# The kept tile of a selective scan's output: summed by accumulating transposes, its skip term put into PSUM first

## What was changed

The scaled tile `kept` is no longer multiplied by the identity as one product of 512 columns. Each of its four blocks of 128 channels is transposed, and the transposes accumulate in the kept bank, so that the bank holds the sum with the channels on the partitions. Ahead of the first step of a unit four products of `skip_diag` and `u_act` put the tile's skip term there; `skip` therefore leaves tile 0 out. At the unit's end `keep_out` copies the bank instead of adding it to y, `turn_y` turns only tiles 1 to 3, and the gating of VectorE is split in two operations: tile 0 from the copy and the other three tiles from PSUM. The buffer `u_act` of the next unit waits for the first add-up too, `turn_y` no longer waits for `keep_out`, and the planner's durations and dependences are changed to match; the constants of the planner are moved, not changed.

```diff
...
@@ -141,7 +140,7 @@
 
 
     LATER = {"ffn_out", "h_turn", "x_turn", "h_step", "x_step", "project_out", "accumulate", "softplus", "keep_resid",
-             "keep_out", "turn_y", "feed", "gate_up", "skip", "delta_u", "h_turn_rest", "down", "scan", "project_x"}
+             "keep_out", "turn_y", "feed", "keep", "gate_up", "skip", "delta_u", "h_turn_rest", "down", "scan", "project_x"}
 
 
     for part, ns, lag in ((("gate", 0), 550, 4200), (("gate", 1), 1100, 3600), ((0,), 550, 5500), (("up", 0), 550, 7000),
@@ -283,7 +282,8 @@
             for j in range(1, TAPS):
                 step("DVE", 663, "tap", u, d, j, after=[("ACT", "project_in", u, d)])
             step("ACT", 520, "tanh_u", u, d, after=[("DVE", "tap", u, d, TAPS - 1)] + [("DVE", "act_u", u, d - 2)])
-            step("DVE", 600, "act_u", u, d, after=[("ACT", "tanh_u", u, d), product(u - 1), ("ACT", "skip", u - 1, ND - 1)])
+            step("DVE", 600, "act_u", u, d, after=[("ACT", "tanh_u", u, d), product(u - 1), ("ACT", "skip", u - 1, ND - 1),
+                                                   ("PE", "keep", NS * (u - 1), KEPT[0])])
         use("project_x", u, parts=[(870, [("DVE", "act_u", u, d)]) for d in range(ND)], readers=[("ACT", 530)],
             bank=next_bank())
         step("SP", 100, "b_out", u, after=[("ACT", "project_x", u)], lag=2500)
@@ -319,7 +319,7 @@
         if u == 0:
             banks[:] = [MIX_BANK, *TURNED]
         for d in range(ND):
-            use("skip", u, d, parts=[(940, [])], readers=[("ACT", 480)], bank=next_bank())
+            use("skip", u, d, parts=[(700, [])], readers=[("ACT", 400)], bank=next_bank())
 
     sp = lambda u, k: ("DVE" if u == 0 or k == 0 else "POOL", "softplus", u, k)
     product = lambda u, half=1: ("DVE", "delta_u", u, half) if u == 0 else ("POOL", "delta_u", u)
@@ -329,9 +329,9 @@
             use("project_z", u, d, parts=[(1712, [sp(u, 1)] * (u + 1 == NU))], readers=[("ACT", 500), ("DVE", 600)])
 
         def gated(d, bank=MIX_BANK):
-            use("turn_y", u, d, parts=[(450, [("DVE", "accumulate", NS * (u + 1) - 1, UK - 1), ("DVE", "keep_out", u),
+            use("turn_y", u, d, parts=[(340, [("DVE", "accumulate", NS * (u + 1) - 1, UK - 1), ("DVE", "keep_out", u),
                                               ("POOL", "keep_resid", min(u + 1, NU - 1))])],
-                readers=[("DVE", 600)], bank=bank)
+                readers=[("DVE", 750)], bank=bank)
 
         if u + 1 < NU:
             for d in range(ND):
@@ -378,7 +378,7 @@
                 step(reader(k), 570 if k in KEPT else 663, "accumulate", m, k,
                      after=[("PE", "turn_h", m, k), ("ACT", "skip", u, ND - 1)] + [("PE", "keep", m - 1, k)] * (k in KEPT))
                 if k in KEPT:
-                    step("PE", 896, "keep", m, k, after=[("ACT", "accumulate", m, k)] + [("DVE", "keep_out", u - 1)] * (n == 0))
+                    step("PE", 440 + 900 * (n == 0), "keep", m, k, after=[("ACT", "accumulate", m, k)] + [("DVE", "keep_out", u - 1)] * (n == 0))
         step("DVE", 660, "keep_out", u, after=[("PE", "keep", NS * (u + 1) - 1, KEPT[-1])])
 
     reader = lambda k: "ACT" if k in KEPT else "DVE"
@@ -1003,7 +1003,8 @@
 
                 def skip(u, d):
                     a.wait_ge(*filled("skip", u, d))
-                    A.activation(y[:, u % 2, :, d * P:(d + 1) * P], mix_bank("skip", u, d).rearrange("p (k d) -> p k d", d=P), ACT.Copy)\
+                    A.activation(y[:, u % 2, BY_VECTOR[0]:, d * P:(d + 1) * P],
+                                 mix_bank("skip", u, d)[:, BY_VECTOR[0] * P:].rearrange("p (k d) -> p k d", d=P), ACT.Copy)\
                         .then_inc(S["bank_free"], 1)
 
                 def decay_of(m, d):
@@ -1176,7 +1177,7 @@
                 def skip(u, d, _):
 
                     bank_is_free("skip", u, d)
-                    for k in range(UK):
+                    for k in BY_VECTOR:
                         last = T.matmul(mix_bank("skip", u, d)[:, k * P:(k + 1) * P], u_act[:, d, k * P:(k + 1) * P],
                                         skip_diag[:, d, :], start=True, stop=True)
                     last.then_inc(S["bank_full"], 1)
@@ -1202,8 +1203,16 @@
                     if n == 0 and u:
 
                         t.wait_ge(S["kept_out"], u)
-                    T.matmul(kept_bank, ident[:, :], kept[:, :], start=(n == 0), stop=(n == NS - 1))\
-                        .then_inc(S["kept_sum"], 1)
+                    if n == 0:
+
+                        for d in range(ND):
+                            T.matmul(kept_bank[:, d * P:(d + 1) * P], skip_diag[:, d, :], u_act[:, d, k * P:(k + 1) * P],
+                                     start=(d == 0), stop=False, skip_group_check=True)
+                    for d in range(ND):
+                        last = T.matmul(kept_bank[:, d * P:(d + 1) * P], kept[:, d * P:(d + 1) * P], ident[:, :],
+                                        start=False, stop=(n == NS - 1), is_transpose=True,
+                                        skip_group_check=True)
+                    last.then_inc(S["kept_sum"], 1)
 
                 def project_z(u, d, _):
                     bank_is_free("project_z", u, d)
@@ -1217,8 +1226,7 @@
                     if d == 0:
 
                         t.wait_ge(S["y_acc"], len(BY_VECTOR) * NS * (u + 1))
-                        t.wait_ge(S["kept_out"], u + 1)
-                    for k in range(UK):
+                    for k in BY_VECTOR:
                         last = T.transpose(mix_bank("turn_y", u, d)[:, k * P:(k + 1) * P], y[:, u % 2, k, d * P:(d + 1) * P], ident[:, :])
                     last.then_inc(S["bank_full"], 1)
 
@@ -1375,6 +1383,7 @@
 
                         v.wait_ge(S["du_done"], delta_no(u - 1))
                         v.wait_ge(*freed("skip", u - 1, ND - 1))
+                        v.wait_ge(S["kept_sum"], NS * (u - 1) + 1)
                     V.scalar_tensor_tensor(u_act[:, d, :], tanh_u_sb[:, d % 2, :], 1.0, conv[:, d, :],
                                            ALU.add, ALU.mult).then_inc(S["u_done"], 1)
 
@@ -1445,8 +1454,7 @@
                 def keep_out(u):
                     v.wait_ge(S["kept_sum"], NS * (u + 1))
                     for k in KEPT:
-                        V.tensor_tensor(y[:, u % 2, k, :], y[:, u % 2, k, :], kept_bank, ALU.add)\
-                            .then_inc(S["kept_out"], 1)
+                        V.tensor_copy(y[:, u % 2, k, :], kept_bank).then_inc(S["kept_out"], 1)
 
                 def project_z(u, d):
                     v.wait_ge(S["tanh_z_done"], ND * u + d + 1)
@@ -1460,7 +1468,14 @@
 
                     v.wait_ge(*freed("project_z", u, d))
                     v.wait_ge(*filled("turn_y", u, d))
-                    V.tensor_tensor(fused[:, d, :], z_of(u, d), mix_bank("turn_y", u, d), ALU.mult).then_inc(S["bank_free"], 1)
+                    if d == 0:
+                        v.wait_ge(S["kept_out"], len(KEPT) * (u + 1))
+                    for k in KEPT:
+                        V.tensor_tensor(fused[:, d, k * P:(k + 1) * P], z_of(u, d)[:, k * P:(k + 1) * P],
+                                        y[:, u % 2, k, d * P:(d + 1) * P], ALU.mult)
+                    of = slice(BY_VECTOR[0] * P, UT)
+                    V.tensor_tensor(fused[:, d, of], z_of(u, d)[:, of], mix_bank("turn_y", u, d)[:, of], ALU.mult)\
+                        .then_inc(S["bank_free"], 1)
 
                 def project_out(u, k2):
                     v.wait_ge(S["resid_done"], u + 1)
```

More of the change, by code:

```diff
@@ L58 @@
 ENGINES = ("SP", "POOL", "ACT", "PE", "DVE")
-PATIENCE_NS, ROUNDS = 40, 18
 CLOCK_WINDOW_NS, CLOCK_SHARE, PACES_BACK = 3413, 0.41, (1.1, 1.15, 1.2, 1.25, 1.3, 1.4)
@@ L81, in run @@
         return at
+PATIENCE_NS, ROUNDS = 40, 18
 HOP_NS = {("ACT", "ACT"): 50, ("ACT", "DVE"): 142, ("ACT", "PE"): 270, ("ACT", "POOL"): 218, ("ACT", "SP"): 145,
```

## The computation

```python
def scan_layer(x):                       # x: (16, 1024, 256), channels 512, 16 states
    xn = rmsnorm(x) * norm_w
    x_ssm, x_gate = split(xn @ w_in, 2)
    u = silu(causal_conv(x_ssm, conv_w) + conv_b)            # 4 taps
    dt_low, B, C = split(u @ w_x, [16, 32])
    delta = softplus(dt_low @ w_dt + 2 * b_dt)
    h = 0
    for t in range(1024):
        h = exp(delta[t] * A) * h + delta[t] * u[t] * B[t]   # per channel and state
        y[t] = sum_n(h[n] * C[t, n])
    y = y + u * D
    return (y * silu(x_gate)) @ w_out + x

def ffn(x):        # fp4(v): blocks of 16, scale max|v|/6, rounded to 8 levels and scaled back
    h = silu(fp4(x) @ fp4(w_gate).T) * (fp4(x) @ fp4(w_up).T)
    return fp4(h) @ fp4(w_down).T

x = x + 0.5 * ffn(layernorm(x))
x = x + scan_layer(layernorm(x))
x = x + 0.5 * ffn(layernorm(x))
```

## Baseline

| | before |
|---|---|
| time, median of 3 runs | 894.76 us (892.61 to 895.17) |
| the profiled execution: its time | 894.26 us |
| its span, slowest of 8 cores | 892.5 us (cores 888.2 to 892.5) |
| busy: VectorE, TensorE | 801.4 us (90%), 705.6 us (79%) |
| busy: ScalarE, GpSimd | 491.3 us (55%), 486.4 us (54%) |
| chain of waits, by engine | PE 33%, DVE 32%, issue 17%, ACT 12%, POOL 4% |
| chain, by line | scan L1419 11%, feed-forward L1259 10% and L1286 6%, weighted sum L1442 6%, state's transposes L1195 6%, add-up of the kept tile L1205 2% |
| granted TensorE clock, mean of a core | 0.898 to 0.904 of full speed |

### One profiled run, no edit

One profiled execution on the slowest core, in us unless ns is written; L12 is line 12 of the kernel. 1 busy time (PEld: TensorE's weight loads), 2 busy tenths in 40 slices (PEclk: granted clock), 3 DMA queues, 4 the chain that ended last, 5 costly groups with the idle time before them and its releaser, 6 DMA issues.

```text
span 892.5 us, 9728 instructions; the slowest of 8 cores (888.2 to 892.5 us)
## 1 busy us (share of the span) xinstructions
PE 705.6 (79%) x2900; PEld 439.9 (49%) x2900; DVE 801.4 (90%) x1051; ACT 491.3 (55%) x1018; POOL 486.4 (54%) x357
## 2 busy tenths in 40 slices
PE   0679998686679678886787797789598969889896
PEld 0356646444246455653355464436355645556664
DVE  6798878899999999998999999998999999999873
ACT  3736565873485455584586449657455445553331
POOL 2624313855367865585558956454985656560311
PEclk9999989798779789997999698898679988999998
DMA  8100010100000100000100110110001100100000
GB/s 260 10 0 2 0 38 0 48 24 25 25 24 12 37 24 24 25 25 24 38 24 12 36 36 25 30 26 24 30 25 41 30 25 30 36 7 7 12 13 19
DMA packets 20389, 25.65 MB, mean 29 GB/s; under 512 B 5536, under 2 KB 11552, under 8 KB 20336
## 3 DMA queue, kind: packets, MB, share of 16 engines
q1 hardware_dynamic: 20336, 25.02, 9.6%
HBM read 22.79 MB, written 2.23 MB: 28 GB/s over the span
## 4 chain that ended last, share of the span: by engine, by line
PE 33%; DVE 32%; issue 17%; ACT 12%; POOL 4%; DMA 1%; DVEq 0%; POOLq 0%; SPq 0%; ACTq 0%
DVE state L1419 11%; PE ps L1259 10%; PE ps L1286 6%; DVE y L1442 6%; PE ps L1195 6%; DVE conv L1365 3%; ACT ps L1018 2%; PE ps L1173 2%; PE ps L1205 2%; PE ps L1232 2%; POOL state L822 1%; ACT summed L915 1%; PE ps L1149 1%; PE ps L1271 1%; ACT kept L1040 1%
## 5 line engine op out<-in xcount | busy, mean ns | idle before, releaser
L822 POOL TENSOR_TENSOR state<-du,b_sb 128x1024 f32<-128x1024 f32 x128 | 306.1, 2413 | 175.4 <-PE ps L1195 163.8
L1419 DVE TENSOR_TENSOR_SCAN state<-ps,state 128x1024 f32<-128x1024 f32 x128 | 291.8, 2280 | 7.8 <-ACT ps L1018 7.4
L1195 PE MATMUL ps<-ident,state 128*128 128x128 f32 x1024 | 185.8, 311 | 99.2 <-DVE y L1442 74.6
L1195 PEld LDWEIGHTS ps<-ident,state 128*128 128x128 f32 x1024 | 132.8, 157 | 208.9 <-DVE y L1442 129.1
L1018 ACT ACTIVATE ps<-delta,a_neg 128x511 f32<-128x511 f32 x256 | 167.0, 682 | 119.4 <-DVE state L1419 117.9
L1259 PE MATMUL ps<-wgu,xqT 128*128 128x352 f32 x512 | 181.2, 482 | 12.3 <-ACT xqT L1055 6.6
L1442 DVE SCALAR_TENSOR_TENSOR y<-ps,csb,y 128x512 f32<-128x512 f32 x192 | 141.5, 737 | 22.8 <-PE ps L1195 22.3
L1259 PEld LDWEIGHTS ps<-wgu,xqT 128*128 128x128 f32 x512 | 93.9, 199 | 65.2 <-issue 27.5
L1286 PE MATMUL ps<-wd,hqT 128*128 128x256 f32 (+1 forms) x384 | 105.8, 412 | 6.9 <-ACT hqT L1093 6.8
L855 POOL TENSOR_TENSOR hq<-hq,h_scale 128x704 f32<-128x704 f32 x32 | 48.3, 1511 | 99.3 <-DVE hq L595 99.3
L1286 PEld LDWEIGHTS ps<-wd,hqT 128*128 128x128 f32 (+1 forms) x384 | 72.2, 201 | 36.3 <-issue 14.0
(11 more groups left out here) (149 smaller groups left out, 1007.7 us busy)
## 6 DMA issues: line engine op xcount, KB each, us to landing
b_sb<-b_rows SPq DMA_DIRECT2D x64, 256.0 KB, 3.1
tokens<-in_L_attn_x SPq DMA_DIRECT2D x4, 512.0 KB, 9.9
out<-tokens SPq DMA_DIRECT2D x16, 128.0 KB, 1.7
win<-in_L_attn_w_in SPq DMA_DIRECT2D x1, 1024.0 KB, 10.7
y<-in_L_ffn_w_down SPq DMA_DIRECT2D x1, 704.0 KB, 8.6
delta<-in_L_ffn_w_gate SPq DMA_DIRECT2D x1, 512.0 KB, 5.4
du<-in_L_ffn_w_up SPq DMA_DIRECT2D x1, 512.0 KB, 8.9
wout<-in_L_attn_w_out SPq DMA_DIRECT2D x1, 512.0 KB, 10.3
```

What stands on the lines that cost most here:

```text
L822: ins = G.tensor_tensor(state[:, m % NST, of, :], du[:, u % 2, of, :], b_sb[:, m % NB, :].unsqueeze(1).to_broadcast([P, ND // 2, UT]), ALU ...
L1195: last = T.transpose(bank(TURNED[k % len(TURNED)])[:, d * P:(d + 1) * P], state[:, m % NST, d, k * P:(k + 1) * P], ident[:, :])
L1419: V.tensor_tensor_scan(flat(state[:, m % NST, of, :]), flat(decay[:, at:at + ND // 2, :]), flat(state[:, m % NST, of, :]), 0.0, ALU.mult, ...
```

## Timing with the edit

The edit cost 2.1% of the run time.

The change made the kernel slower: 911.78 us (median) against 894.57 us, a ratio of 1.0210 (95% interval 1.0185 to 1.0235). The profiled execution took 911.42 us, its span on the slowest core was 909.6 us; the mean granted TensorE clock of a core fell from about 0.90 to about 0.865. Since single cores often ran at a lower clock than the other cores of the same kernel, a kernel is also given by its median core, the median span of the cores within 0.012 of its highest granted clock: 889 to 890 us at 0.90 before, 907.5 us at 0.865 after.

What follows compares the result with a forecast made beforehand. VectorE was taken to set the pace where the change acts, busy 93.8 of 100 us between 200 and 300 us. Terms: -7 us (add-up) + 2.5 us (gating) = about -4.5 us, giving 890 us, range 883 to 897 us.

Steps and rivals of the forecast that it cites:

- The term of the gating: VectorE's gating of tile 0: sixteen gatings split in two, each second operation about 0.16 us of fixed time, +2.5 us.
- The step on the order: All engines: their order is planned anew, which spreads the forecast time by some microseconds.
- The gain of the add-up: TensorE's add-up of the kept tile: about 35 us less work by transposes, mostly off the path, -7 us taken.
- The named way to the other side: TensorE's granted clock falls further with less work, slower feed-forward matmuls give back more than saved: 899 us; chance of slower 0.19.

## Review

### Why the prediction was wrong

It forecast 890 us from three terms: 7 us gained on the chain of waits by a shorter add-up, 2.5 us lost to a second gating operation, and a new order of all engines that spreads the time by some microseconds. It named a falling TensorE clock as the way to a slower kernel, 899 us. Measured were 911.8 us. The spans below are those of the median core, the median of a kernel's cores at its highest granted clock: 889 to 890 us before, 907.5 us after.

**The main cause is a wait of the new gating of tile 0: with its operand read from PSUM in place of SBUF, and all else as in the changed kernel, the span fell from 907.5 to 896.7 us.** That is 10.8 of the 18 us lost. (The gating then reads tile 1's bank, so that run leaves out tile 0's own values.) In the new order this rests on the core spans, as the ratios, 1.0210 and 1.0150 (1.0055 to 1.0244), overlap. With the new operations in the order of before, the same exchange took the span from 903.3 to 896.2 us and the ratio from 1.0224 (1.0160 to 1.0289) to 1.0074 (1.0032 to 1.0116), which is clear of noise.

**The other 6 to 7 us come from the new order and the new operations together, and the runs don't part them.** Without the gating's wait the new operations take 896 to 897 us in either order. The order of before was a better fit for its own operations than any other order that was tried for them, but why the new operations lose in it too stays open.

**The term of the gating was mis-sized.** It counted 2.5 us, the fixed time of sixteen second operations at 0.16 us. Without the wait that is right: with its operand in PSUM each takes 0.28 us, and both gatings together 13.3 us (3.4 + 1.1 + 6.6 + 2.2) in place of 10.6 us (8.1 + 2.5), +2.7 us. But tile 0 now comes from SBUF, the other operand z lies there too, and such an operation waited while GpSimd multiplied the feed: up to 2.03 us for 0.28 us of work. All sixteen pairs took 20.9 us (11.1 + 1.1 + 6.5 + 2.2), +10.3 us. This bears out the Trainium skill, "SBUF — State Buffer", section "Who interferes with whom": "A DVE instruction with two SBUF inputs contends with a GpSimd instruction that reads SBUF", while one with at most one such input, outside the two-port modes, does not. The trace agrees on both: the nine gatings of 128 columns that took over 0.4 us ended 0.14 to 0.15 us behind a feed of GpSimd, and one of 384 columns, from PSUM, took its usual 0.54 us within a GpSimd multiplication. The kernel's planner keeps some VectorE steps clear of GpSimd by a list (`PORT_STEPS` and `PORT_PARTS`); the gating isn't in it, before or after, so the new order took no account of this wait.

**The step on the order failed: it was sized as a spread of some microseconds, and for the operations of before it was 17 us.** In the new order, with nothing else changed, they took 906.8 us in place of 889.3 us (ratio 1.0214). The kernel before ran the best of the four orders that were measured for its operations: two replans that differ only in one assumed duration (900 for 896 ns, 950 for 940 ns) gave about 898 us, the order of after 907 us, the original 889 to 890 us. The first replan's ratio is 1.0107 (0.9996 to 1.0218), and the second has none. For the new operations the step from the order of before to that of after is 4 us (903.3 to 907.5 us), and a third order gave 916 us. Where the 17 us arise can be seen with the operations of before in the new order: between 180 and 320 us VectorE waits 18.7 us in place of 8.2 us, and over the whole span it is busy for 811.6 us in place of 801.4 us, mostly in operations with two SBUF operands, of which a few instances wait for GpSimd.

**The gain of the add-up came in the new order, but not in the order of before.** It shrank from 81.5 to 47.7 us, as 64 x 0.54 us said. The forecast took 7 us from it, a third of VectorE's wait for turned tiles. Transposes in place of plain products in the new order gained 8.5 us (916.0 to 907.5 us), and that wait fell from 29.5 to 22.5 us. So the mechanism holds there; that the size fits is partly luck, as the third was a guess and the clock was not counted: with the transposes its mean was 0.865, with plain products 0.886, and TensorE's other lines took 622.2 us in place of 605.9 us (715.8 - 82.2 - 15.1 - 4.5 - 8.1), so about half of the saved 34.5 us went back. In the order of before no gain is seen: with the gating's wait removed the new operations still took 6 us more than the old ones, and the wait for turned tiles grew from 22.3 to 27.9 us. Whether it was the clock (0.88 in place of 0.90) or the order's fit isn't settled.

**The named way to the other side was half right.** The clock did fall, from 0.90 to 0.865, and of the 32.8 us of saved TensorE time 26.9 us came back as longer times of its other matmuls. But it isn't what made the kernel slower: the operations of before in the new order lost 17 us at a clock of about 0.895, and plain products in the changed kernel brought the clock up by 0.02 and the span to 916.0 us. The Trainium skill, "TensorE: Matmul & The Clock Gate", "Part 4: PE-mode transpose", says of one kernel that the full clock doesn't engage in transpose mode. Here the clock only fell in that direction, from 0.886 to 0.865; as the transposes were also less work, no run tells the kind of work from its amount.

**The parts don't simply add.** In the new order the steps are: the order itself 17.5 us (889.3 to 906.8 us), the new layout with the split gating and plain products 9.2 us (906.8 to 916.0 us), transposes in place of these products -8.5 us, together 18.2 us. In the order of before the new operations cost 14 us, and the new order then adds 4 us. What both ways share is the gating's wait, 10.8 and 7.1 us.

### What to carry to other kernels

An order that a planner gives is a part of the kernel and has to be measured as one: a new order with identical operations moved this kernel by 8 to 17 us, more than the change itself could bring, so run the new operations in the old order and the old ones in the new before judging either, and don't expect the two to add up. When an operand moves from PSUM to SBUF, look at whether the operation's other operand lies in SBUF too and GpSimd is busy then: the wait is booked as busy time of the operation, and the spread from the shortest to the longest instance of a line gives it away. Time saved on TensorE by taking matmul work away may come back as a lower clock for everything else; read the mean granted clock before counting it.

### What the hardware showed that was not expected

- A multiplication of 128 x 128 elements on VectorE took 0.28 us with one operand in PSUM and up to 2.03 us with both in SBUF while GpSimd was busy; the operation itself was the same.
- Four transposes and four plain products give the same sums in PSUM, 47.7 against 82.2 us for 64 tiles, but at a mean granted clock of 0.865 against 0.886. On these cores the trace shows it at full or at half speed (2.4 or 1.2 GHz) but for a few us, so the means tell how long it was at the lower level: about 27% of the span at 0.865, 23% at 0.886, and 20% before, at 0.90.
